# Gathers from the first tile on, and the resident scores of twelve images between the last image's tiles

### Which function is being tuned?

```python
def cosine_attention(x):                 # B, C, H, W
    f = x.reshape(B, C, H * W)
    colsum = f.sum(axis=2)
    score = jnp.einsum('bcn,bc->bn', f, colsum)
    norm = jnp.maximum(jnp.linalg.norm(score, axis=1, keepdims=True), EPS)
    return (score / norm).reshape(B, H, W)

def conv_layer(x, pw_w, pw_b):
    s = cosine_attention(x)
    y = jnp.einsum('bchw,oc->bohw', x, pw_w) + pw_b[None, :, None, None]
    s_ = cosine_attention(y)
    raise_sp = jax.nn.softmax(s_ - s, axis=0)          # over the 16 images
    att_score = jax.nn.sigmoid(s_ * (1.0 + raise_sp))[:, None, :, :]
    return y * att_score

return x + conv_layer(_gn(x), pw_w, pw_b)   # _gn: group norm, 32 groups of 2 channels
```

### What was edited?

The first four tiles are gathered by GpSimd like all others, instead of being loaded by the sync engine's queue; the first gather stands ahead of the clearing of buffers, and the sync queue begins with the first resident pair. The early coefficients are made between the tiles of image 14 (counted from 0), one image earlier than before. The early resident scores, which stood between the late coefficient steps, are made between the tiles of the last image: two units (one piece and one pair, four products each) behind each of twelve tiles. The late ones stay between the late steps, a piece at a time, and the sums are closed by the last product instead of a product with zeros. On ScalarE the first score rows, exponentials and gate go ahead of copies of products.

```diff
-            load_first_tiles()
+            load_resident(0)
             sp.dma_start(masks_sb[:, :], masks).then_inc(masks_loaded, DMA)
...
-            for pair in range(PAIRS):
+            for pair in range(1, PAIRS):
                 load_resident(pair)
...
-            nc.gpsimd.memset(zeros[:, :], 0.0).then_inc(cleared, 1)
-            nc.gpsimd.memset(x_t[:, :, :, :, C:G], 1.0).then_inc(cleared, 1)
-            nc.gpsimd.memset(w_pair[:, :], 0.0).then_inc(cleared, 1)
-            nc.gpsimd.memset(wt_pair[:, :], 0.0).then_inc(cleared, 1)
-            nc.gpsimd.memset(score_w[:, :], 0.0).then_inc(cleared, 1)
-
-
-            pool.wait_ge(cleared, 5)
             for j in range(QUADS):
...
             def gather_tile(t):
 
-                pool.wait_ge(tile_turned, t + 1 - IN_SLOTS)
+                at_least(pool, tile_turned, t + 1 - IN_SLOTS)
...
             pool.wait_ge(run_made, QUADS)
-            for t in range(IN_SLOTS, TILES):
+            gather_tile(0)
+            nc.gpsimd.memset(zeros[:, :], 0.0).then_inc(cleared, 1)
+            nc.gpsimd.memset(x_t[:, :, :, :, C:G], 1.0).then_inc(cleared, 1)
+            nc.gpsimd.memset(w_pair[:, :], 0.0).then_inc(cleared, 1)
+            nc.gpsimd.memset(wt_pair[:, :], 0.0).then_inc(cleared, 1)
+            nc.gpsimd.memset(score_w[:, :], 0.0).then_inc(cleared, 1)
+            for t in range(1, TILES):
                 gather_tile(t)
...
-            for h in range(2):
-                half_gram(B - 2, h, 0)
...
-            add_parts(range(B // 4 - 1))
...
-            def resident_scores(r, when):
-
-                first, end = PAIRS_OF[when]
-                for p in range(first, end):
-                    for j in range(QUADS):
-                        nc.tensor.matmul(resident_ps[r][j * QUAD:(j + 1) * QUAD, :],
-                                         score_w[:, p * 2 * B:(p + 1) * 2 * B],
-                                         piece_x[:, r, p, j * PART:(j + 1) * PART],
-                                         start=False, stop=False, skip_group_check=True)
-                if end == PAIRS and r % 2 == 1:
-
-                    open_or_close(resident_banks[r // 2], False).then_inc(scores_summed, 2)
-
-
-            last_image = B - 1
-            for k in range(TILES_PER):
+            def resident_scores(r, p):
+
+                for j in range(QUADS):
+                    last = nc.tensor.matmul(resident_ps[r][j * QUAD:(j + 1) * QUAD, :],
+                                            score_w[:, p * 2 * B:(p + 1) * 2 * B],
+                                            piece_x[:, r, p, j * PART:(j + 1) * PART],
+                                            start=False, stop=(p == PAIRS - 1), skip_group_check=True)
+                if p == PAIRS - 1 and r % 2 == 1:
+                    last.then_inc(scores_summed, 2)
+
+            def open_sums(sums):
+
+                nc.tensor.matmul(sums, zeros[:, 0:P], zeros[:, 0:1].to_broadcast([P, sums.shape[-1]]),
+                                 start=True, stop=False, skip_group_check=True)
+
+
+            def counted_tile(image, k):
+
                 h = 0 if k < HALF_TILES[0] else 1
                 at = k - h * HALF_TILES[0]
                 if at == 0:
 
-                    pe.wait_ge(gram_kept, last_image * 2 + h - 1)
-                gram_tile(h, last_image * TILES_PER + k, (last_image * TILES_PER + k) % XT_SLOTS,
+                    pe.wait_ge(gram_kept, image * 2 + h - 1)
+                gram_tile(h, image * TILES_PER + k, (image * TILES_PER + k) % XT_SLOTS,
                           first=(at == 0), last=(at == HALF_TILES[h] - 1))
-                if k == 2:
+
+            add_parts(range(B // 4 - 1))
+            for k in range(TILES_PER):
+                counted_tile(B - 2, k)
+                if k == 1:
                     sums_by_group("early", 2)
-                if k == 5:
+                if k == 4:
                     through_conv("early", 3)
-                if k == 8:
+                if k == 7:
                     back_through_conv("early", 4)
+            units = [(r, p) for p in range(PAIRS_OF["early"][1]) for r in range(SLOTS)]
+            for k in range(TILES_PER):
+                counted_tile(B - 1, k)
+                if k == 0:
+
+                    pe.wait_ge(dve_coef, dve_at["score_w_3_early"])
+                    pe.wait_ge(resident_loaded, PAIRS_OF["early"][1] * DMA)
+                if k < SLOTS // 2:
+                    open_sums(resident_banks[k])
+                for unit in units[2 * (k - SLOTS // 2):2 * (k - SLOTS // 2) + 2] if k >= SLOTS // 2 else []:
+                    resident_scores(*unit)
+            def late_scores(r):
+                for p in range(*PAIRS_OF["late"]):
+                    resident_scores(r, p)
+
             add_parts([B // 4 - 1])
-
-            pe.wait_ge(dve_coef, dve_at["score_w_3_early"])
-            pe.wait_ge(resident_loaded, PAIRS * DMA)
-            for sums in resident_banks:
-                open_or_close(sums, True)
-
-            resident_scores(0, "early")
             sums_by_group("late", 6)
-            resident_scores(1, "early")
             through_conv("late", 7)
             back_through_conv("late", 6)
-            resident_scores(2, "early")
+            pe.wait_ge(resident_loaded, PAIRS * DMA)
 
             pe.wait_ge(dve_coef, dve_at["score_w_3_late"])
...
-            resident_scores(3, "early")
+            late_scores(0)
             pe.wait_ge(dve_coef, dve_at["part_forms_1"])
             nc.tensor.matmul(banks[:, 6, 0:6 * PAIRS], same_image, parts[:, :, :].rearrange("q t p -> q (t p)"),
                              start=True, stop=True).then_inc(pe_coef, 1)
-            resident_scores(0, "late")
-            resident_scores(1, "late")
+            late_scores(1)
             pe.wait_ge(dve_coef, dve_at["norm2"])
             for h in range(2):
                 last = nc.tensor.matmul(banks[:, 7, 4 * PAIRS * h:4 * PAIRS * (h + 1)], row_of_image[h],
                                         to_rows[:, :, :, :].rearrange("q a t p -> q (a t p)"), start=True, stop=True)
             last.then_inc(pe_coef, 1)
-            resident_scores(2, "late")
-            resident_scores(3, "late")
+            late_scores(2)
             pe.wait_ge(dve_coef, dve_at["all_rows"])
             for a in range(2):
                 last = nc.tensor.matmul(banks[:, 4, a:a + 1], all_rows[:, a, :, :].rearrange("q j r -> q (j r)"),
                                         first_row, start=True, stop=True)
             last.then_inc(pe_coef, 1)
 
+            late_scores(3)
             pe.wait_ge(resident_squared, SLOTS)
...
+            conv_weights("early")
             keep_gram(B - 2)
-            conv_weights("early")
...
             act.wait_ge(tile_summed, TILES)
-            y_out(0, 0, 0, 0)
-            y_out(0, 0, 0, 1)
             act.wait_ge(dve_coef, dve_at["row_b"])
             score_rows_out(0)
+            y_out(0, 0, 0, 0)
+            exponentials(0)
+            y_out(0, 0, 0, 1)
+            gate_out(0)
             y_out(0, 1, 1, 0)
-            exponentials(0)
             y_out(0, 1, 1, 1)
-            gate_out(0)
             pieces(0, False)
...
-                if isinstance(rnd, int) and rnd == 0:
-                    dve.wait_ge(tile_loaded[u], QUADS * DMA)
-                else:
-                    dve.wait_ge(tile_gathered[u], rnd * (CH * DMA))
+                dve.wait_ge(tile_gathered[u], (rnd + 1) * (CH * DMA))
...
-            LATE = (B - 1) * TILES_PER + 3
-            assert LATE % IN_SLOTS == 0 and IN_SLOTS % XT_SLOTS == 0
+            EARLY = (B - 2) * TILES_PER + 2
+            assert EARLY % IN_SLOTS == 0 and IN_SLOTS % XT_SLOTS == 0
             turn_round(0)
-            with dve.Fori(1, LATE // IN_SLOTS) as rnd:
+            with dve.Fori(1, EARLY // IN_SLOTS) as rnd:
                 turn_round(rnd)
             dve.wait_ge(weights_loaded, 6 * DMA)
             dve.wait_ge(masks_loaded, DMA)
             step("b_times_n", ts(b_times_n[:, :], b_col[:, :], float(N), None, ALU.mult))
             take_grams("early")
-            turn_tiles(LATE, LATE + 3)
+            turn_tiles(EARLY, EARLY + 3)
             normed("early", 2)
-            turn_tiles(LATE + 3, LATE + 6)
+            turn_tiles(EARLY + 3, EARLY + 6)
             convolved("early", 3)
-            turn_tiles(LATE + 6, LATE + 9)
+            turn_tiles(EARLY + 6, EARLY + 9)
             score_weights("early", 4)
-            turn_tiles(LATE + 9, TILES)
+            turn_tiles(EARLY + 9, TILES)
             take_grams("late")
```

More of the change, by code:

```diff
@@ L81, in build_kernel @@
     DMA = 16
-    x_bc = x.rearrange("b (e c) h w -> b c e (h w)", e=CH)
     x_rows = x.rearrange("b c h w -> (b c) (h w)").rearrange("(p r) n -> r p n", r=P)
@@ L235, in build_kernel @@
         cleared = sem("cleared")
-        tile_loaded = [sem(f"tile_loaded{i}") for i in range(IN_SLOTS)]
         tile_turned = sem("tile_turned")
@@ L291, in _ @@
         def _(sp):
```

(9 more changed lines are left out.)

### What does the profiler show before the change?

The page is one execution under the profiler, slowest core; times in us unless marked ns, Lnnn a source line. Parts: engine busy times, 40 slices in busy tenths (PEclk is TensorE's granted clock), DMA queues, the critical chain, the costliest instruction groups (busy, mean ns, idle before and its releaser), DMA issues.

```text
span 2141.1 us, 58208 instructions
## 1 busy us (share of the span) xinstructions
PE 1917.8 (90%) x23632; PEld 1164.3 (54%) x23632; DVE 1892.7 (88%) x1920; ACT 875.2 (41%) x1467; POOL 612.7 (29%) x725
## 2 busy tenths in 40 slices
PE   5877777877777889999999999999999999999997
PEld 5776766767677544444444444444444444444443
DVE  5877877878778599999999999999999999999998
ACT  0110101101102265555555555555555555555554
POOL 4765666666666111111111111111111111111100
PEclk9999999999999999999999999999999999999999
DMA  9999999999999389899999999999999999999985
GB/s 323 399 395 372 391 384 389 388 391 393 393 406 356 150 308 389 326 383 387 381 388 384 386 385 381 389 380 387 385 388 384 388 382 386 390 382 384 392 333 216
DMA packets 209270, 791.94 MB, mean 370 GB/s; under 512 B 16384, under 2 KB 16384, under 8 KB 209024
## 3 DMA queue, kind: packets, MB, share of 16 engines
q0 software_dynamic: 133248, 499.17, 62.7%
q1 hardware_dynamic: 75904, 290.97, 34.0%
HBM read 521.63 MB, written 268.44 MB: 369 GB/s over the span
## 4 chain that ended last, share of the span: by engine, by line
PE 45%; DVE 21%; DMA 15%; issue 10%; POOL 5%; ACT 2%; DVEq 1%; SPq 0%
PE banks L569 25%; PE banks L582 10%; DMA tiles_in<-in_x,run_of_row 10%; DVE turned_or_y L973 7%; PE banks L601 7%; DVE turned_or_y L759 6%; DVE piece_x L979 5%; DMA turned_or_y<-in_x,run_of_row 4%; POOL tiles_in L364 3%; PE banks L425 2%; ACT turned_or_y L710 2%; POOL turned_or_y L364 1%; DVE turned_or_y L957 1%; DMA turned_or_y<-in_x 1%; DVE turned_or_y L950 1%
## 5 line engine op out<-in xcount | busy, mean ns | idle before, releaser
L569 PE MATMUL banks<-piece_x,conv_w 128*128 128x512 f32 x2024 | 966.1, 600 | 0.0
L710 ACT ACTIVATE turned_or_y<-banks,conv_b 128x512 f32<-128x512 f32 x1024 | 703.5, 687 | 503.0 <-PE banks L569 489.9
L425 PE MATMUL banks<-turned_or_y 128*64 128x65 f32 x15360 | 524.8, 229 | 182.2 <-DVE turned_or_y L759 142.5
L973 DVE TENSOR_TENSOR turned_or_y<-turned_or_y,banks 128x1024 f32<-128x1024 f32 x512 | 613.6, 1208 | 54.7 <-ACT turned_or_y L710 53.8
L979 DVE TENSOR_TENSOR piece_x<-turned_or_y,piece_x 128x1024 f32<-128x1024 f32 x506 | 609.5, 1215 | 0.0
L425 PEld LDWEIGHTS banks<-turned_or_y 128*64 128x64 f32 x15360 | 492.8, 143 | 214.1 <-DVE turned_or_y L759 159.4
L759 DVE STREAM_TRANSPOSE turned_or_y<-tiles_in 128x2048 f32<-128x2048 f32 x180 | 415.1, 2308 | 123.1 <-DMA tiles_in<-in_x,run_of_row 60.2
L569 PEld LDWEIGHTS banks<-piece_x,conv_w 128*128 128x128 f32 x2024 | 343.6, 190 | 298.3 <-issue 176.2
L376 POOL DMA_DIRECT2D piece_x<-in_x x237 | 166.4, 702 | 1185.2 <-DMA out<-piece_x 1152.7
L364 POOL DMA_INDIRECT tiles_in<-in_x,run_of_row x354 | 331.8, 937 | 202.4 <-DVE turned_or_y L759 136.4
L601 PEld LDWEIGHTS banks<-turned_or_y,grams_or_select 128*128 128x128 f16 x2048 | 194.3, 98 | 348.7 <-issue 251.0
(11 more groups left out here) (106 smaller groups left out, 278.0 us busy)
## 6 DMA issues: line engine op xcount, KB each, us to landing
out<-piece_x SPq DMA_DIRECT2D x253, 1024.0 KB, 9.0
piece_x<-in_x POOLq DMA_DIRECT2D x237, 1024.0 KB, 9.7
piece_x<-in_x SPq DMA_DIRECT2D x8, 2048.0 KB
tiles_in<-in_x,run_of_row POOLq DMA_INDIRECT x354
tiles_in<-in_x SPq DMA_DIRECT2D x12, 256.0 KB, 5.8
tiles_in<-in_x POOLq DMA_DIRECT2D x3, 1024.0 KB, 7.4
out<-tiles_in SPq DMA_DIRECT2D x3, 1024.0 KB, 8.9
turned_or_y<-in_x,run_of_row POOLq DMA_INDIRECT x118
```

The lines of the kernel that those rows point to most:

```text
L425: done = nc.tensor.matmul(gram_ps[h][d * C:(d + 1) * C, :], block[:, 0:C], block, start=first and j == 0, stop=last and j == BLOCKS // 2 - ...
L569: nc.tensor.matmul(y_ps[k], conv_w[:, p, :], x_of(i, u, p)[:, k * BANK:(k + 1) * BANK], start=True, stop=True).then_inc(conv_done, 1)
L710: nc.scalar.activation(y_sb[:, n % Y_SLOTS, k * BANK:(k + 1) * BANK], y_ps[k], ACT.Identity, bias=conv_b[:, p:p + 1], scale=1.0).then_inc( ...
L973: tt(y_sb[:, n % Y_SLOTS, :], y_sb[:, n % Y_SLOTS, :], gate_ps[n % 2], ALU.mult).then_inc(gated, 1)
```

### What were the times without the change?

| | |
|---|---|
| time, median of three runs | 2144.07 us (2142.51 to 2144.34) |
| time of the profiled execution | 2142.82 us |
| its span in the profile | 2141.1 us |
| VectorE (DVE) busy | 1892.7 us (88%) |
| TensorE (PE) busy | 1917.8 us (90%) |
| ScalarE (ACT) / GpSimd (POOL) busy | 875.2 / 612.7 us |
| moved by the DMA engines | 791.94 MB, mean 370 GB/s |
| GB/s in slices 13, 14 and 15 of 40 | 356, 150, 308 |
| GB/s in slices 18 to 38 of 40 | 380 to 392 |
| chain that ended last | PE 45%, DVE 21%, DMA 15%, issue 10% |

### Did it help?

The edit hardly moved the run time (-0.33%).

The changed kernel took 2137.92 us (median of 15 runs, 2134.44 to 2148.05) beside 2146.87 us (15 runs, 2142.51 to 2153.11) of the kernel before on the same chip: ratio 0.9967, 95% interval 0.9956 to 0.9978. The profiled execution took 2137.92 us, its span is 2136.2 us. The forecast was 12 us less: the direction came, the size did not.

What follows compares the result with a forecast made beforehand. Transfers were taken to bound the statistics part and the gated stage, with a serial tail between. The terms -4.5 + 2 - 7 - 2.5 = -12 us gave 2132 us, range 2125 to 2139; faster by over 0.2% at 0.87.

Steps and rivals of the forecast that it cites:

- ScalarE's order: Behind the last image: first score rows no longer wait for the first product's second half, exponentials ahead of the next product; -2.5 us.
- The start: First 20 us: resident load first and gathers from the first tile on win back half of 8.9 us lost; -4.5 us.
- The tail: Serial stretch behind the last tiles: four early score sets go, 11.2 us of TensorE, not all on the chain; -7 us.
- The coefficient steps: Beside image 14: the early coefficient steps only move one image earlier; 0 us.
- The last image: Its tiles: tile plus two score units take TensorE over 3.0 us instead of 2.9, for twelve tiles; +2 us.
- The strongest rival, a lower clock in the last image: Tile and scores take some 6 us for thirteen tiles; +38 against -14, about 2168 us; chance of slower 0.04.
- what the first part saves reaches the end: From the first part to the kernel's end: its saving should last, the gated stage being bound by transfers; no separate size.
- transfers bind this stage: Gated stage behind the tail: transfers are the limit again, at some 385 GB/s; no separate term.

### Why was the prediction wrong in size, and where the gain comes from?

**Main cause.** The whole gain is the start's. With only the start changed (gathers from the first tile on, the clearing of buffers behind the first of them, the first resident pair ahead), the kernel took 2138.21 us beside 2146.81 (8.2 us less; 5.6 to 10.9); with everything but that changed, 2145.70 (ratio 1.0001, 0.9989 to 1.0012). The moves of coefficients and scores and ScalarE's order had been forecast at 7.5 us less; together they gave nothing.

In the kernel before, sixteen loads of the first tiles, each to 32 partitions, kept the transfers fully busy at 232 GB/s between 5 and 20 us; gathers to all 128 partitions with the resident pair ahead moved 380. With the resident pair put ahead of these loads, the loads by themselves moved 226 GB/s, and with the gathers alone 3.6 us were won: the gain takes both. Image 0 ended 6.9 us earlier in the changed kernel and 7.6 with the start alone, of which 6.4 were left at the first gated product, with which the second stage begins. The Trainium skill (SBUF — State Buffer, "Door 1: The DMA port swizzle") says that partitions 0 to 31 reach 8 of the 16 ports and gives about 218 GB/s as the asymptote for them. The 226 and 232 GB/s here are near it and somewhat above it, in a queue whose loads go round all four quarters of the partitions. No run here varied the partitions alone: gathers and loads also differ in queue and size.

**The start** was forecast at -4.5 us, as half of the 8.9 us lost in the first 20 us. It was -6.9 at the end of image 0 and -8.2 by itself in time: right in mechanism, too small.

**The tail: the step that failed.** The forecast took 7 us off for the four early sets of resident scores (2.80 us each), and put nothing down for a slower clock of what TensorE still had to do there. The tail is the stretch from the last copy of a Gram matrix to the first gated product; the forms are 32 small products behind the late coefficient steps. With the sets put back alone the tail took 33.49 us instead of 30.04, so taking them out won 3.45 us, half of the forecast, and all of it ahead of the forms (9.33 us from the last copy to them instead of 12.80; from them to the end of the tail 20.71 and 20.69, though a set less stood there). What the forecast put at nothing is the lower clock: TensorE, left with 0.04 to 0.66 of every 2 us to do, was granted half its clock from 718 to 729 us and again from 735 us on. The mean granted clock of the tail was 0.72, and 0.95 with the sets in it or in the kernel before. The forms took 3.14 us instead of 1.82, the first late scores 1.94 instead of 1.07; these two add up to 2.2 us, an estimate of what the lower clock took, since the second lies only partly on the chain. The Trainium skill (TensorE: Matmul & The Clock Gate, "Part 1: The HAM clock gate") says that activity releases the throttle. The kernel with the sets in the tail agrees, at the full clock through the forms. Products on zeros in the gaps did not hold it (forms 3.17 us, in one run).

The forecast's other 2.5 us, for ScalarE's order, came nearly: the order, the closing of the sums and the late scores by single pieces together come to 1.5 to 2.0 us (33.49 with the sets in place, beside 34.95 to 35.54 in the four profiles with the old tail).

**The coefficient steps** were forecast at 0 for moving one image earlier: the second step that failed. Image 14 took 47.8 to 49.5 us (mean 48.5) in the four profiles with the coefficients beside it, and 44.7 to 47.3 (mean 45.8) in the four without: some 2.7 us, an estimate from single profiles.

**The last image** was forecast at +2 us, because a tile with two units of scores takes TensorE over 3.0 us. That period was right (3.01 us), and as a difference the term came out near: +1.1 in the profiles of before and changed, +1.7 with the new start in both (45.89 to 47.55). But this is luck, for two larger changes hide in it. The forecast compared 3.0 with 2.9 us a tile, read from a last image that still had the coefficient steps in it. With the coefficients moved and the scores left behind the last tile the last image took 41.58 us from copy to copy, 4.3 less than with the coefficients in it (45.89), and 2.74 us a tile as the forecast counted; with the scores between the tiles it took 47.55, so they cost 6.0 us there. The profile before could have shown this: its images 1, 3, ... 13, which like the last have no resident pair to load and had no coefficient steps beside them, took 38.5 to 41.1 us. Image 13 of the kernel before lies between these copies:

```profile
582.90 0.21 ACT L627 COPY grams_or_select<-banks 128x65 f32 x1 [15.87 <-PE banks L425]
...
621.40 0.21 ACT L627 COPY grams_or_select<-banks 128x65 f32 x1 [15.04 <-PE banks L425]
```

**The sum.** With the sizes read here (start, coefficient steps, last image, sets, order) it is -6.9 + 2.7 + 1.7 - 3.45 - 2.0 = -8.0 us instead of -12, an estimate from single profiles, beside the 7.1 (4.7 to 9.4) measured.

**The move of the scores as a whole** took 3.45 us out of the tail and put 6.0 into the last image, where TensorE became the limit. With only that undone the kernel took 2132.95 us beside 2146.81, 11.4 us less than the kernel before (8.4 to 14.6), where the changed one gained 7.1. This is near the 12 us forecast for the whole, by another sum; the two intervals just overlap, so that it beats the changed kernel is likely and not certain.

**The strongest rival, a lower clock in the last image,** did not come: between 670 and 712 us the granted clock was 1.00, where the kernel before had a mean of 0.93 in its last image. (The +38 us put down for it are 40 by the forecast's own figures, 13 tiles x 3.1.) The lower level came behind the last image, where TensorE had been relieved.

**What stays open.** That what the first part saves reaches the end held: from the first gated product on, all eight profiles took 1393.0 to 1393.8 us. That transfers bind this stage, as the forecast had it, is not shown: between 800 and 2100 us of the kernel before the transfers' share was 1.00 and TensorE was busy 1283 of 1300 us. The spans of the two profiles differ by 4.9 us, the times by more. From the copy behind image 0 to that behind image 14 the eight profiles took 603 to 620 us, though that stretch differs between the kernels only beside image 14. The kernel before was the fastest there (603.3), so a single pair of profiles hides part of the gain.

### What carries over to other kernels?

Work fills a gap for free only in an engine that stays under the pace of the stage with it: take the stage's period without the work that leaves it at the same time (2.74 us a tile here, not 2.9) and add what comes in (2.09 + 0.93 forecast, 3.01 measured). Work taken out of a serial tail is worth only what of it the other engines' steps do not cover (3.45 of 11.2 us here), and part of that can be lost again if the engine, with less to do, falls to its lower clock (some 2.2 us here, already taken off the 3.45). Look at the first microseconds of a kernel bound by transfers: a full busy share says nothing of the rate, and GB/s beside it does.

### What did the runs show of the hardware that was not expected?

Transfers at a share of 1.04 moved 226 GB/s when each went to 32 partitions (10 to 25 us, with the resident pair ahead of the old loads), and 419 at 1.02 when they covered all 128 (5 to 10 us of the changed kernel). TensorE's granted clock fell to 0.50 behind a stretch in which it was busy 1.33, 1.82 and 0.82 of 2 us, for the most part with products on zeros. The pace of the same gathers, from image 0 to image 14, varied from 603 to 620 us between the eight profiles.
